# Scaled keys kept as float32 by ranges instead of three bf16 planes, with scores from 64-row float32 matmuls

### Which function is being tuned?

```python
def _L1_xattn_ref(x, cond, Wq, bq, Wkv, bkv, Wp, bp):
    ...
    q = (x @ Wq + bq).reshape(1, B * N, H, hd)
    kv = (cond @ Wkv + bkv).reshape(1, -1, 2, H, hd)
    ...
    q = _fq_sym(q, axis=-1)      # round(q / s) * s, s = max|q| / 127 per row and head
    k = _fq_sym(k, axis=-1)
    v = _fq_sym(v, axis=2)       # one scale per head column over all keys
    attn = jnp.einsum('bhqd,bhkd->bhqk', q, k)
    attn = jax.nn.softmax(attn.astype(jnp.float32), axis=-1)
    attn = _fq_unsigned(attn, axis=-1)
    out = jnp.einsum('bhqk,bhkd->bhqd', attn, v)
    ...
```

### What does the change do?

The transposed keys stay float32 in one tile and are stored in k_d, laid out by head pair, range and side, each side 64 lanes by 1,024 keys; groups of 512 keys go to the two sides in turn. A group of four tiles is stored by eight DMAs of 64 lanes instead of three of 128. A range is loaded with one DMA of 128 lanes (side 0 on lanes 0 to 63, side 1 on lanes 64 to 127). The queries are float32, the same 64 rows on both halves. A chunk of 1,024 scores is two float32 matmuls of 64 rows and 512 columns, into two banks. The early scores use chunks of 1,024 on banks 0, 1 and 6, 7, spread over four events of which the last two are new and have no key or value work. The scores stand in the same order of keys as before.

```diff
-        self.kA_d = nc.dram_tensor("kA_d", [D, 2, KEYS], BF16, kind="Internal").ap()
-        self.kB_d = nc.dram_tensor("kB_d", [D * KEYS], BF16, kind="Internal").ap()
+        self.k_d = nc.dram_tensor("k_d", [NP, -(-KEYS // (4 * BANK)), 2, 2 * HD, 2 * BANK], F32, kind="Internal").ap()
...
-    EVENTS = KT + LAG
+    EVENTS = KT + 4
...
-        self.k3 = sb("k3", [P, 2, 3, ND, GT * P], BF16)
+        self.kt = sb("kT", [P, 2, ND, GT * P])
...
-            for a in range(3):
-                dst = self.env.kA_d[:, a, k0:k0 + w] if a < 2 else third[:, at:at + w]
-                sp.dma_start(dst.rearrange("(g p) k -> p g k", p=P), self.k3[:, g % 2, a, :, 0:w]).then_inc(self.k_stored[g % 2], 16)
+            w, r, half, at = self.width(g), g // 4, g % 2, g % 4 // 2 * BANK
+            for b in range(ND):
+                for n in range(2):
+                    sp.dma_start(self.env.k_d[2 * b + n, r, half, :, at:at + w],
+                                 self.kt[n * 2 * HD:(n + 1) * 2 * HD, g % 2, b, 0:w]).then_inc(self.k_stored[g % 2], 16)
...
             if t >= 1:
-                pe.wait_ge(self.r1_ready, t)
+                pe.wait_ge(self.kT_ready, t)
...
             act.wait_ge(self.kT_full, t + 1)
-            nc.scalar.copy(self.k3[:, g % 2, 0, :, self.in_group(t)], src).then_inc(self.hi_ready, 1)
-            act.wait_ge(self.r1_ready, t + 1)
-            nc.scalar.copy(self.k3[:, g % 2, 1, :, self.in_group(t)], self.r1[:, :, 0:n]).then_inc(self.mid_ready, 1)
+            nc.scalar.copy(self.kt[:, g % 2, :, self.in_group(t)], self.kTbank.rearrange("p (g k) -> p g k", g=ND)[:, :, 0:n]).then_inc(self.kT_ready, 1)
...
-            pool.wait_ge(self.mid_ready, t + 1)
-            nc.gpsimd.tensor_tensor(self.k3[:, g % 2, 2, :, self.in_group(t)], self.r1[:, :, 0:n], self.k3[:, g % 2, 1, :, self.in_group(t)],
-                                    ALU.subtract).then_inc(self.lo_ready, 1)
...
-            dve.wait_ge(self.hi_ready, t + 1)
-            if t >= 1:
-                dve.wait_ge(self.lo_ready, t)
-            nc.vector.tensor_tensor(self.r1[:, :, 0:n], src, self.k3[:, (t // self.GT) % 2, 0, :, self.in_group(t)], ALU.subtract).then_inc(self.r1_ready, 1)
...
-        EARLY_EVENTS, PER_RANGE = 2, loads.RANGE // BANK
+        EARLY_EVENTS, PER_RANGE = 4, loads.RANGE // (2 * BANK)
...
                         if m == 0:
-                            pe.wait_ge(qT_ready, 3)
+                            pe.wait_ge(qT_ready, 2)
+                            pe.wait_ge(kv.k_used, KT)
...
-        self.early_banks = env.bank[5:7]
+        self.early_banks = [env.psum[:, i * BANK:(i + 2) * BANK] for i in (0, 6)]
...
     def load_keys(self, sp, n):
         (p, r), i = divmod(n, self.NR), n % self.RING
-        sp.dma_start(self.kA[:, i, 0:k1 - k0], self.env.kA_d[p * 2 * HD:(p + 1) * 2 * HD].rearrange("h a k -> (h a) k")[:, k0:k1]).then_inc(self.k_loaded[i], 16)
-        sp.dma_start(self.kB[:, i, 0:(k1 - k0) // 2], third).then_inc(self.k_loaded[i], 16)
+        if r < self.NR - 1:
+            sp.dma_start(self.k[:, i, :], self.env.k_d[p, r].rearrange("s h k -> (s h) k")).then_inc(self.k_loaded[i], 16)
+            return
...
     def score(self, dst, p, k0, n):
-        self.env.nc.tensor.matmul(dst[:, 0:n], self.env.qT[:, p, :], self.kA[:, i, at:at + n], start=True, stop=False)
         for side in range(2):
-            a, b = max(at, side * half), min(at + n, (side + 1) * half)
-            if a < b:
-                last = self.env.nc.tensor.matmul(dst[:, a - at:b - at], self.q_sides[:, side, p, :], self.kB[:, i, a - side * half:b - side * half],
-                                                 start=False, stop=b == at + n)
+            lanes, w = slice(side * C, (side + 1) * C), min(BANK, n - side * BANK)
+            last = self.env.nc.tensor.matmul(dst[:, side * BANK:side * BANK + w], self.qT[lanes, p, :], self.k[lanes, i, at:at + w], start=True, stop=True)
         return last
```

More of the change, by code:

```diff
@@ L52, in __init__ @@
         self.fold = self.sb(ctx, "fold", [P, C], F32)
-        self.qT = self.sb(ctx, "qT", [P, NP, P], BF16)
         self.sq = self.sb(ctx, "q_scale", [P, NP], F32)
         self.vmax = self.sb(ctx, "vmax", [P, D], F32)
-        self.first_max = self.sb(ctx, "first_max", [P, -(-KEYS // BANK)], F32)
+        self.first_max = self.sb(ctx, "first_max", [P, -(-KEYS // (2 * BANK))], F32)
         self.common = self.sb(ctx, "common", [P, KEYS + 2 * (KT - KT // 2) * 2 * HD], F32)[:]
-        self.kA_d = nc.dram_tensor("kA_d", [D, 2, KEYS], BF16, kind="Internal").ap()
-        self.kB_d = nc.dram_tensor("kB_d", [D * KEYS], BF16, kind="Internal").ap()
+        self.k_d = nc.dram_tensor("k_d", [NP, -(-KEYS // (4 * BANK)), 2, 2 * HD, 2 * BANK], F32, kind="Internal").ap()
         self.v_d = nc.dram_tensor("v_d", [NP, P, KT, 2 * HD], F32, kind="Internal").ap()
@@ L73, in end_stage @@
         self.nc.all_engine_barrier()
[L76 to L80, removed]
 class Steps:
@@ L239, in __init__ @@
         self.w_hi, self.w_lo, self.bkv = sb("w_hi", [P, ND, 2 * D], F32R), sb("w_lo", [P, ND, 2 * D], F32R), sb("bias", [P, 2 * D])
-        self.k3 = sb("k3", [P, 2, 3, ND, GT * P], BF16)
+        self.kt = sb("kT", [P, 2, ND, GT * P])
         self.kn = [sb(f"kn{i}", [P, D]) for i in range(3)]
         self.ks = [sb(f"ks{i}", [P, 2, H]) for i in range(2)]
-        self.r1 = sb("r1", [P, ND, P])
         self.vt = [sb(f"values{i}", [P, NP, GT, 2 * HD]) for i in range(2)]
@@ L253, in __init__ @@
         self.kn_ready, self.kd_ready, self.kT_full = sem("kn_ready"), sem("kd_ready"), sem("kT_full")
-        self.hi_ready, self.r1_ready, self.mid_ready, self.lo_ready = sem("hi_ready"), sem("r1_ready"), sem("mid_ready"), sem("lo_ready")
+        self.kT_ready = sem("kT_ready")
         self.k_stored, self.v_stored = ([env.nc.alloc_semaphore(f"kv_{n}_stored{i}") for i in range(2)] for n in "kv")
@@ L314, in sync, with keys_stored @@
         t = j - self.LAG
-        if t >= 0 and t == self.group(t // GT)[-1]:
+        if 0 <= t < KT and t == self.group(t // GT)[-1]:
             g = t // GT
-            sp.wait_ge(self.lo_ready, t + 1)
-            k0, w = g * GT * P, self.width(g)
-            third, at = plane_three(self.env, k0)
-            for a in range(3):
-                dst = self.env.kA_d[:, a, k0:k0 + w] if a < 2 else third[:, at:at + w]
-                sp.dma_start(dst.rearrange("(g p) k -> p g k", p=P), self.k3[:, g % 2, a, :, 0:w]).then_inc(self.k_stored[g % 2], 16)
[L324 to L330, removed]
+            sp.wait_ge(self.kT_ready, t + 1)
+            w, r, half, at = self.width(g), g // 4, g % 2, g % 4 // 2 * BANK
[3 more added lines that the diff above has]
+                                 self.kt[n * 2 * HD:(n + 1) * 2 * HD, g % 2, b, 0:w]).then_inc(self.k_stored[g % 2], 16)
+    def keys_stored(self, eng, groups):
         for i in range(2):
-            eng.wait_ge(self.k_stored[i], 48 * len(range(i, groups, 2)))
+            eng.wait_ge(self.k_stored[i], 2 * ND * 16 * len(range(i, groups, 2)))
     def values_stored(self, eng, tiles):
@@ L357, in tensor @@
         t = j - self.LAG
-        if t >= 0:
+        if 0 <= t < KT:
             pe.wait_ge(self.kd_ready, t + 1)
             if t >= 1:
-                pe.wait_ge(self.r1_ready, t)
+                pe.wait_ge(self.kT_ready, t)
             n = self.rows(t)
@@ L394, in scalar @@
         t = j - self.LAG
-        if t >= 0:
+        if 0 <= t < KT:
             g, n = t // self.GT, self.rows(t)
             if t % self.GT == 0 and g >= 2:
-                act.wait_ge(self.k_stored[g % 2], 48 * (g // 2))
+                act.wait_ge(self.k_stored[g % 2], 2 * ND * 16 * (g // 2))
             act.wait_ge(self.kT_full, t + 1)
-            src = self.kTbank.rearrange("p (g k) -> p g k", g=ND)[:, :, 0:n]
-            nc.scalar.copy(self.k3[:, g % 2, 0, :, self.in_group(t)], src).then_inc(self.hi_ready, 1)
-            act.wait_ge(self.r1_ready, t + 1)
-            nc.scalar.copy(self.k3[:, g % 2, 1, :, self.in_group(t)], self.r1[:, :, 0:n]).then_inc(self.mid_ready, 1)
+            nc.scalar.copy(self.kt[:, g % 2, :, self.in_group(t)], self.kTbank.rearrange("p (g k) -> p g k", g=ND)[:, :, 0:n]).then_inc(self.kT_ready, 1)
     def gpsimd_split(self, pool, t):
@@ L425, in gpsimd @@
             nc.gpsimd.tensor_tensor(heads, heads, repeat(self.ks[j % 2][0:n, 0, :].rearrange("p (h a) -> p h a", a=1), 2, HD), ALU.mult).then_inc(self.kd_ready, 1)
-        t = j - self.LAG
-        if t >= 0:
-            g, n = t // self.GT, self.rows(t)
-            pool.wait_ge(self.mid_ready, t + 1)
-            nc.gpsimd.tensor_tensor(self.k3[:, g % 2, 2, :, self.in_group(t)], self.r1[:, :, 0:n], self.k3[:, g % 2, 1, :, self.in_group(t)],
-                                    ALU.subtract).then_inc(self.lo_ready, 1)
     def vector_begin(self, dve):
@@ L475, in vector @@
```

(91 more changed lines are left out.)

### Where does the old version spend its time?

One profiled execution on the slowest core, in us unless ns is written; L12 is line 12 of the kernel. 1 busy time (PEld: TensorE's weight loads), 2 busy tenths in 40 slices (PEclk: granted clock), 3 DMA queues, 4 the chain that ended last, 5 costly groups with the idle time before them and its releaser, 6 DMA issues. The chain is left out here.

```text
span 1390.0 us, 18492 instructions; the slowest of 8 cores (1370.0 to 1390.0 us)
## 1 busy us (share of the span) xinstructions
PE 1212.5 (87%) x6715; PEld 805.7 (58%) x6715; DVE 969.5 (70%) x1836; ACT 461.4 (33%) x724; POOL 512.0 (37%) x457
## 2 busy tenths in 40 slices
PE   6999999999989997998798999966888777878747
PEld 5576675675666775656575656733555453347622
DVE  6777586586686887657866546976878772768841
ACT  3242232232222232222132212214988891731011
POOL 2444343343344443323333333313656651051200
PEclk9899999899999998999899999988999997986769
DMA  9799997979848657514489995889999978985000
GB/s 264 214 242 229 242 237 231 241 215 253 198 107 247 127 133 209 128 46 107 106 282 250 245 293 128 226 177 281 322 323 323 324 250 269 331 262 173 1 5 4
DMA packets 186377, 286.53 MB, mean 206 GB/s; under 512 B 16360, under 2 KB 117352, under 8 KB 186160
## 3 DMA queue, kind: packets, MB, share of 16 engines
q1 hardware_dynamic: 165264, 232.48, 62.5%
q10 hardware_dynamic: 21024, 52.88, 11.8%
HBM read 219.62 MB, written 65.71 MB: 205 GB/s over the span
## 5 line engine op out<-in xcount | busy, mean ns | idle before, releaser
L347 PE MATMUL banks<-kv_w_hi,kv_ctxT_hi 128*128 128x512 f32 x808 | 346.9, 429 | 27.0 <-POOL kv_ctxT_lo L410 14.5
L347 PE MATMUL banks<-kv_w_hi,kv_ctxT_lo 128*128 128x512 f32 x808 | 327.7, 406 | 0.0
L347 PE MATMUL banks<-kv_w_lo,kv_ctxT_hi 128*128 128x512 f32 x808 | 327.2, 405 | 0.0
L425 POOL TENSOR_TENSOR kv_kn<-kv_kn,kv_ks 128x512 f32<-128x512 f32 (+1 forms) x101 | 106.0, 1049 | 377.0 <-DVE kv_kn L475 377.0
L347 PEld LDWEIGHTS banks<-kv_w_hi,kv_ctxT_hi 128*128 128x128 f32 x808 | 159.4, 197 | 94.3 <-issue 49.8
L403 ACT CAST kv_k<-kv_r 128x512 bf16<-128x512 f32 (+1 forms) x101 | 62.1, 615 | 384.1 <-DVE kv_r L483 384.1
L410 POOL TENSOR_TENSOR kv_ctxT_lo<-kv_ctxT,kv_ctxT_hi 128x512 fp32r<-128x512 f32 (+1 forms) x101 | 130.8, 1295 | 156.0 <-ACT kv_ctxT_hi L379 156.0
L347 PEld LDWEIGHTS banks<-kv_w_hi,kv_ctxT_lo 128*128 128x128 f32 x808 | 159.0, 197 | 36.5
L347 PEld LDWEIGHTS banks<-kv_w_lo,kv_ctxT_hi 128*128 128x128 f32 x808 | 160.1, 198 | 29.0 <-issue 1.0
L467 DVE TENSOR_TENSOR kv_kn<-banks,kv_bias 128x512 f32<-128x512 f32 (+1 forms) x101 | 69.4, 687 | 116.6 <-PE banks L347 116.3
L430 POOL TENSOR_TENSOR kv_k<-kv_r,kv_k 128x512 bf16<-128x512 f32 (+1 forms) x101 | 117.2, 1160 | 25.4 <-ACT kv_k L403 25.4
(11 more groups left out here) (400 smaller groups left out, 1854.8 us busy)
## 6 DMA issues: line engine op xcount, KB each, us to landing
kv_ctxT<-ctxT SPq DMA_DIRECT2D x50, 512.0 KB, 11.9
v_d<-kv_values SPq DMA_DIRECT2D x25, 1024.0 KB, 6.7
kA_d<-kv_k SPq DMA_DIRECT2D x50, 512.0 KB, 9.4
common<-ctxT SPq DMA_DIRECT2D x24, 1024.0 KB, 15.2
common<-ctx ACTq DMA_DIRECT2D x48, 512.0 KB
common<-kA_d SPq DMA_DIRECT2D x44, 512.0 KB, 13.2
ca_values<-v_d ACTq DMA_DIRECT2D x24, 544.0 KB, 8.7
kB_d<-kv_k SPq DMA_DIRECT2D x25, 512.0 KB, 11.6
```

The costliest lines, as they stand in the source:

```text
L347: last = self.env.nc.tensor.matmul(bank, a[:, c, :], b[:, c, f], start=c == 0 and m == 0, stop=c == ND - 1 and m == 2)
L425: nc.gpsimd.tensor_tensor(heads, heads, repeat(self.ks[j % 2][0:n, 0, :].rearrange("p (h a) -> p h a", a=1), 2, HD), ALU.mult).then_inc(se ...
```

### How long did it take before?

| | |
|---|---|
| time, median of 3 | 1377.6 us |
| span of the profiled execution, slowest core (5) | 1390.0 us |
| spans of the 8 cores | 1370.0 to 1390.0 us |
| TensorE busy | 1212.5 us, 87% |
| VectorE busy | 969.5 us, 70% |
| ScalarE busy | 461.4 us, 33% |
| GpSimd busy | 512.0 us, 37% |
| DMA moved | 286.53 MB, mean 206 GB/s |
| key and value events | about 12 to 925 us |
| cross attention | about 925 to 1155 us |

### What was expected?

TensorE was taken to bound the first stretch, VectorE and ScalarE to be cross attention's ceiling once load waits went. 1377.6 - 11 - 22 + 2 = 1346.6; predicted 1346 us, range 1318 to 1385.

### Faster or slower?

Change in run time: -3.8%.

The changed kernel takes 1327.86 us, the median of four runs (1325.65 to 1350.2), against 1377.73 us; the ratio is 0.9619 (95% interval 0.9572 to 0.9667). In the run of 1350.2 us two cores had a lower granted clock than the others (0.923 and 0.928), and the ratio leaves it out. The time is about 50 us less, inside the stated range, with 31 us forecast.

A forecast was written before the change was run, and what follows sets the result against it.

The forecast's parts named there:

- two savings and a price: Whole kernel: 11 us saved in the first stretch, 22 us in cross attention, 2 us added for float32 matmuls.
- The first stretch, forecast 11 us: Key and value projection, bound by TensorE: dropping per-tile helper work saves 11 us, other waits taking over some.
- at most 23.5 us can come back: First stretch: the transposes' 23.5 us wait for VectorE's first residual caps the saving, as TensorE's own work stays.
- Cross attention, forecast 22 us less 2: Keys at 4 bytes instead of 6 remove most of TensorE's 39.9 us load wait: 22 us saved, 2 us float32 price.
- VectorE and ScalarE as the ceiling: Cross attention: each busy 147.3 of 180 us, unchanged, so at most 33 us saved; at share 0.93, 158 us.
- The price of float32, forecast 2 us: Cross-attention scores: 64-row halves overlap, 1,024 keys still cost 0.9 us on TensorE; 2 us added for imperfect overlap.
- the ending at 1406 us: Cross attention: halves don't overlap, step grows from 1.55 to 2.45 us, total about 1406 us; chance of slower 0.17.

The follow-up runs named there:

- the last two experiments: The changed kernel plus, per tile on constants, one VectorE subtraction alone (1332.7 us), or a ScalarE cast and GpSimd subtraction alone (1328.3 us).

### Why was the prediction right in direction and range, and short in size?

The kernel got about 50 us faster; 31 us had been forecast, from two savings and a price.

**The first stretch, forecast 11 us, measured 28 to 43 by core.** This term failed. The prediction said that, since TensorE's own work stays, "at most 23.5 us can come back", the idle time that the profile ascribed to the transposes' wait on VectorE's subtraction. That wait was not a cap, and it was the wrong thing to count. Take cores with little or no time at the granted clock of 0.81 (undisturbed cores; the changed kernel takes 1320.7 us on them). With the wait alone put back, and next to no work, they took 1322.9 us: 2 us, though TensorE waited 10.6 us at that place again. With the three removed operations put back on constants, none of them freeing the bank, they took 1341.5 us: 21 us, without any such wait. With operations and order both put back they took 1352.0 us: 31 us, and the wait was 26.9 us. So the main cause of the measured gain is the removed work of VectorE, ScalarE and GpSimd per tile (0.7, 0.6 and 1.2 us, 101 times), together with the chain that tied it to the transpose bank: 31 of the roughly 50 us. VectorE was busy 640 of the first 890 us before and 581 of 862 after; TensorE meets its backlog at several places: at the transposes, after the softmax in batch cross attention, and before the output of self attention is transposed. With the wait at the transposes restored, waits elsewhere shrank by 8.4 us; with the work restored and not the wait, the two at the other places grew from 11.0 to 20.0 us. The range of 28 to 43 us by core has a second part: in this stretch the cores of the kernel before had 74 to 137 us at the granted clock of 0.81, the changed kernel none (see the clock below).

**Cross attention, forecast 22 us less 2, measured 15 to 24 by core.** The mechanism held: before, the DMA engines were busy 0.94 of core 3's stretch and TensorE waited 32 us for key planes; after, 0.83 and no such wait of note. Loading the keys at 6 bytes an element again, with the float32 scores kept, returned 10 to 12 us of it. What makes up the rest is open. The prediction named VectorE and ScalarE as the ceiling; what ended up bounding the stretch is TensorE, busy 184.7 of 195 us.

**The price of float32, forecast 2 us, was mis-sized.** The two 64-row halves overlap, so the ending at 1406 us, feared if they did not, did not come: a pair takes 1.13 us, against 1.96 us for two full-height float32 matmuls. This is what the Trainium skill describes (TensorE: Matmul & The Clock Gate, "The mechanism"): tiles of different row groups run at once, and the trace agrees, with each half writing a bank of its own. But TensorE's step per 1,024 keys rose from 1.55 to 1.85 us, 0.3 us on about a hundred steps. Its busy time in the stretch rose by only 15 us (169.6 to 184.7); with fewer waits it also spent 3 us of the stretch at half the clock instead of 27, which by an estimate gives back some 12. It showed little in the time, for TensorE had stood 32 us for loads in the same stretch. That the net of the stretch came out near the forecast is luck: the forecast took VectorE and ScalarE for the bound and put the price at 2 us, and what bounds the stretch is TensorE, with a price of some 30 by its longer steps (an estimate, 0.3 us times a hundred).

**The clock, not in the sum.** Before, each core had 76 to 137 us at a granted clock of 0.81; after, the four cores of one die had none, and those of the other 28 to 105 us. The Trainium skill (TensorE: Matmul & The Clock Gate, "Seeing it yourself") tells of a peak-current limiter that grants 13/16 of the clock under dense load. The value agrees; by that section a whole die is held, while here often one pair of a die's cores was and the other not (last section), and the measurement decides. Its cost can be estimated from the run with the old chain put back: two cores with 314 us at 0.81 took 1380 and 1382 us, four with none 1347 to 1355, so about 30 us for 314. By this estimate the 76 to 137 us of the profile before are worth 7 to 13 us. The half clock, 1.2 GHz, has a smaller part: in the first stretch of core 3 it was granted for 38 us before and for 27 after, with 41 us on a core with the old chain put back; the difference of 11 us is worth about half of that, again an estimate. The clock of 0.81 is not the main cause: among cores little touched by it the kernel before took 1372.9 us (31 core spans on two chips, 1368.8 by those of one) and the changed one 1320.7, 48 to 52 us apart, as much as the whole. Whether less work on the other engines makes the limiter act less was not settled.

### What carries over to other kernels?

Where several engines feed a busy TensorE, don't cap the worth of removed helper work by the one idle row that names it: the same backlog shows up under other names, so a wait row is neither a floor nor a ceiling. Restore the wait without the work and the work without the wait; here they cost 2 and 21 us, and both together 31, so the two also feed each other. Where loads hide a bound, price the new compute step against the engine that stands idle for them: 0.3 us more a step on TensorE cost nothing visible while it took the place of load waits.

### What did the runs show of the hardware that was not expected?

A granted clock of 0.81 occurs while TensorE is busy all the time, with next to no idle time ahead of it: on core 3 of the kernel before it was busy all of the 12 us from 176 to 188 us, at full clock, and 1.98 of the 2 us in which the clock fell. A window soon after (busy of TensorE first, granted clock third from the end):

```profile
192.00:194.00 2.00, 2.00 (x13) 1.79 (x12) 1.97 (x3) 0.71 (x2) 1.41 (x1) 0.81 0.79 277
```

It often came by pairs of cores. In the profile with the old chain put back, cores 0 and 1 had mean clocks of 0.949 and 0.944, cores 2 and 3, of the same die, 0.908 each. In the changed kernel cores 4 and 5 had 105 us at 0.81, cores 6 and 7 of that die 28 and 31 us, at other times. But it need not: on the chip of the last two experiments all four cores of one die had 670 to 753 us of it.

GpSimd slows beside one kind of VectorE instruction and not beside another. GpSimd's scaling of keys, with the extra VectorE operation beside it (core 2, three operations on constants):

```profile
L413 POOL TENSOR_TENSOR kv_kn<-kv_kn,kv_ks 128x512 f32<-128x512 f32 x100 | 142.3, 1423 | 354.4 <-DVE kv_kn L462 354.4
```

In the changed kernel, core 2:

```profile
L407 POOL TENSOR_TENSOR kv_kn<-kv_kn,kv_ks 128x512 f32<-128x512 f32 x100 | 105.5, 1055 | 410.2 <-DVE kv_kn L450 410.2
```

It took 1423 ns instead of 1055 (1422 with VectorE's operation alone, 1053 with the other two alone). The operation on constants reads both of its inputs from SBUF. The removed subtraction read one from PSUM, and beside it the scaling took 1049 ns, in the kernel before and with the old chain put back. The two lie alike in time. Start us, us, in the kernel before (core 3):

```profile
306.50 0.68 DVE L483 TENSOR_TENSOR kv_r<-banks,kv_k 128x512 f32<-128x512 f32 x1
306.66 1.05 POOL L425 TENSOR_TENSOR kv_kn<-kv_kn,kv_ks 128x512 f32<-128x512 f32 x1 [3.74 <-DVE kv_kn L475]
```

And with the three operations on constants (core 2):

```profile
302.37 0.68 DVE L466 TENSOR_TENSOR kv_r<-kv_bias 128x512 f32<-128x512 f32 x1
302.53 1.43 POOL L413 TENSOR_TENSOR kv_kn<-kv_kn,kv_ks 128x512 f32<-128x512 f32 x1 [3.76 <-DVE kv_kn L462]
```

Both times GpSimd starts 0.16 us after VectorE, so it is where the inputs lie that makes the difference. The Trainium skill (GPSIMD Engine Reference, "1. Specifications") lists contention with VectorE instructions that have two SBUF inputs, and the trace agrees. So the kernels with VectorE's operation on constants carry a contention that the kernel before did not have, and their 12 and 21 us may overstate the removed work by it. By how much was not tried; TensorE's waits for the scaling grew only from 2.0 to 2.7 us.
